# Both heads of a pair in one attention step, in 64 by 64 pieces of TensorE, and softmax denominators inverted on VectorE

## What was changed

A step is now one chunk of queries, one tile of 128 keys and both heads of the pair; a pair still has 40 steps, and they are planned two at a time. The scores of a step are four matmuls of 64 rows by 64 columns of TensorE, one for each head and half of the key tile; the zeros in `QZ` are gone (`QM`). The weighted values and the denominators are eight matmuls of 64 by 64: in the first part the lower 64 keys meet the values (bank 4) and the upper 64 keys meet ones (bank 5), in the second part the other way round, and the second part waits for the first to end. Bank 4 holds both heads' sums and bank 5 both heads' denominators. VectorE copies both banks to memory at the end of a chunk; for pairs 0 to 6 it then inverts the denominators with `reciprocal` in four pieces of 128 columns spread over the following steps, and multiplies. In pair 7 ScalarE still inverts them, once for both heads. ScalarE's exponential now covers exactly the columns that the tile needs (1024, 768, 512 or 256). There are six `pt` buffers where there were four, and the values follow the scores by four steps where it was three. GpSimd's fills of zeros and ones are gone.

```diff
--- before.py
+++ after.py
@@ -23,7 +23,7 @@
 NCH = S // TC
 EPS = 1e-5
 KB = 1024
-LAG = 3
+LAG = 4
 EARLY_PAIRS = 6
 WO_ORDER = [2, 3, 4, 5, 6, 7, 0, 1]
...
@@ -157,10 +157,11 @@
     xcl = at("xcl", [2, 2, TC], F32, R_W + 8 * KB)
     wst0 = at("wst0", [3, NM, 128], F32, R_V)
 
-    V = [at(f"V{i}", [16, 2, 192], BF16, R_V + 12 * KB * i) for i in range(2)]
-    QZ = [at(f"QZ{i}", [2, S], BF16, R_QK + 12 * KB * i) for i in range(2)]
-    KM = [at(f"KM{i}", [S], BF16, R_QK + 12 * KB * i + 8 * KB) for i in range(2)]
-    pt = at("pt", [4, 2, TC], BF16, R_PT)
+    V = [at(f"V{i}", [16, 2, 128], BF16, R_V + 12 * KB * i) for i in range(2)]
+    QM = [at(f"QM{i}", [S], BF16, R_QK + 12 * KB * i) for i in range(2)]
+    KM = [at(f"KM{i}", [S], BF16, R_QK + 12 * KB * i + 4 * KB) for i in range(2)]
+    pt = [at(f"pt{i}", [2, TC], BF16, R_PT + 2 * KB * i if i < 4 else R_QK + 2 * KB * i) for i in range(6)]
+    oacc = [at(f"oacc{i}", [TC], F32, R_V + 20 * KB + 2 * KB * i) for i in range(2)]
     wqk = at("wqk", [2, NM, 128], BF16, R_W)
     wvb = at("wvb", [NM, 256], BF16, R_W + 4 * KB)
...
@@ -386,15 +383,17 @@
 
 
 
-    ORDER = [(0, 0), (1, 0), (0, 1), (1, 1), (2, 0), (2, 1), (3, 0), (3, 1)]
-    ORDER7 = [(0, 0), (0, 1), (1, 0), (1, 1), (2, 0), (2, 1), (3, 0), (3, 1)]
-    steps = []
-    for p in range(NP):
-        for it, (c, h) in enumerate(ORDER7 if p == NP - 1 else ORDER):
-            for r in range(2 * c + 2):
-                steps.append((p, c, h, r, 2 * c + 2, 8 * p + it))
+    steps = [(p, c, kt) for p in range(NP) for c in range(NCH) for kt in range(4 * c + 4)]
     NS = len(steps)
     pair_end = {p: max(i for i in range(NS) if steps[i][0] == p) for p in range(NP)}
+
+    def first_key(i):
+        p, c, kt = steps[i]
+        return max(0, 128 * (kt - 4 * c))
+
+    def unit_end(i):
+        p, c, kt = steps[i]
+        return kt == 4 * c + 3
 
@@ -462,18 +461,17 @@
 
     def share(k):
 
-
         due = 0
-        for u in range(40):
-            p, c, h, r, n, it = steps[u]
-            last = steps[u - 4][3] == steps[u - 4][4] - 1
-            act = 1005 - 422 * (r == n - 1) + 1040 * last
-            lost = sum(128 * max(0, 2 * r + j - 4 * c) for j in range(2))
-            free = 1.6 * act - 2 * (1024 - lost) / 2.4
-            due += free
+        for u in range(0, 40, 2):
+            act, cols = 0, 0
+            for v in (u, u + 1):
+                act += 0.3 + 0.835e-3 * 2 * (TC - first_key(v))
+                j = 40 + v - LAG
+                cols += TC - first_key(v) + 2 * (TC - first_key(j))
+            due += max(0.2, 1.06 * act - cols / 2400 - 0.2)
             if u <= k:
                 part = due
-        return min(part / due * 40 / 39.5, 1)
+        return part / due
@@ -489,40 +487,54 @@
                 return
             acc += 1
 
-    for i in range(NS + LAG + 3):
+    for i in range(0, NS + LAG, 2):
+        js = [j for j in (i - LAG, i - LAG + 1) if j >= 0]
+        ends = [j for j in js if unit_end(j)]
         if i < NS:
-            p, c, h, r, n, it = steps[i]
+            p = steps[i][0]
             k = i - 40 * p
             if k == 0:
                 if win is not None:
                     pull(10 ** 6)
                 win, acc = (window(p) if p < NP - 1 else window7()), 0
-            if (p, k) in hooks:
-                do(*hooks[p, k])
-            if i == 1:
-                do("bound_out", 0, 5)
-            do("s", i)
+            for u in (k, k + 1):
+                if (p, u) in hooks:
+                    do(*hooks[p, u])
             if p == 0:
-                want = 3 if k == 0 else max(10, (k - 2) * 108 / 37)
+                want = 6 if k == 0 else max(10, (k - 1) * 108 / 37)
             elif p < NP - 1:
                 want = share(k) * (96 + 3)
             else:
-                want = 3 * k if k < 9 else 24 + (k - 8) * 6.6
+                want = 3 * k + 3 if k < 8 else 24 + (k - 7) * 6.6
+            do("s", i)
+        for j in ends:
+            if steps[j][0] == NP - 1:
+                do("ln", j)
+        if i == 0:
+            do("bound_out", 0, 5)
+        for j in js:
+            do("av_first", j)
+        if i < NS:
+            do("s", i + 1)
+        for j in js:
+            do("av_second", j)
+        for j in ends:
+            do("keep_out", j)
         for step in later.pop(i, []):
             do(*step)
-        j = i - LAG
-        if 0 <= j < NS:
-            tight = steps[j][3] == 0 and j > 0 and steps[j - 1][4] == 2 and i < NS
-            if tight:
-                pull(want)
-            do("av", j)
-            if steps[j][3] == steps[j][4] - 1:
-                later.setdefault(j + LAG + 1, []).append(("invert", j))
-                later.setdefault(j + LAG + 2, []).append(("multiply", j))
-        else:
-            tight = False
-        if i < NS and not tight:
+        for j in ends:
+            if steps[j][0] == NP - 1:
+                later.setdefault(i + 2, []).append(("invert", j))
+                later[i + 2].append(("multiply", j))
+            else:
+                for q in range(4):
+                    later.setdefault(i + 2 + 2 * q, []).append(("reciprocal", j, q))
+                later[i + 8].append(("multiply", j))
+        if i < NS:
             pull(want)
+    for i in sorted(later):
+        for step in later[i]:
+            do(*step)
...
@@ -869,37 +886,51 @@
                 else:
                     bank(2 * sl)
                     bank(2 * sl + 1)
-                for j in range(2):
-                    kt = 2 * r + j
-                    lo = max(0, 128 * (kt - 4 * c))
-                    mm = e.matmul(ps[:, 2 * sl + j, lo:TC], KM[s][:, 128 * kt:128 * (kt + 1)],
-                                  QZ[s][:, h, TC * c + lo:TC * (c + 1)], start=True, stop=True)
+                for h in range(2):
+                    rows = slice(64 * h, 64 * h + 64)
+                    for half in (0, 64):
+                        mm = e.matmul(ps[half:half + 64, 2 * sl + h, lo:TC],
+                                      KM[s][rows, 128 * kt + half:128 * kt + half + 64],
+                                      QM[s][rows, TC * c + lo:TC * (c + 1)], start=True, stop=True)
                 mm.then_inc(*s_mm.mark(i))
                 freed[2 * sl] = freed[2 * sl + 1] = exped, i
-            elif name == "av":
+            elif name in ("av_first", "av_second"):
                 i = a[0]
-                p, c, h, r, n, it = steps[i]
-                gr, pr = p // 2, p % 2
-                b = 4 + it % 2
-                if r == 0:
-                    bank(b)
-                w.wait_ge(*pt_made(i))
-                w.wait_ge(*v_dve.at((gr, 2 * r)))
-                w.wait_ge(*ones_set.at(gr % 2))
-                for j in range(2):
-                    kt = 2 * r + j
-                    lo = max(0, 128 * (kt - 4 * c))
-                    mm = e.matmul(ps[:, b, lo:TC], V[gr % 2][:, kt, pr, 64 * h:64 * h + 128], pt[:, i % 4, j, lo:TC],
-                                  start=(kt == 0), stop=(kt == 4 * c + 3), skip_group_check=True)
-                mm.then_inc(*av_mm.mark(i))
-                freed[b] = attn_dve, (p, c, h)
+                p, c, kt = steps[i]
+                gr, pr, lo = p // 2, p % 2, first_key(i)
+                second = name == "av_second"
+                if second:
+                    w.wait_ge(*av_half.at(i + 1 - i % 2))
+                else:
+                    if kt == 0:
+                        bank(4)
+                        bank(5)
+                    if i >= 2:
+                        w.wait_ge(*av_mm.at(i - i % 2 - 1))
+                    w.wait_ge(*pt_made(i))
+                    w.wait_ge(*v_dve.at((gr, kt - kt % 2)))
+                for half in (0, 64):
+                    rows = slice(half, half + 64)
+                    weighted = (half == 0) != second
+                    for h in range(2):
+                        if weighted:
+                            lhs = V[gr % 2][rows, kt, pr, 64 * h:64 * h + 64]
+                        else:
+                            lhs = blk2[rows, rows]
+                        mm = e.matmul(ps[64 * h:64 * h + 64, 4 if weighted else 5, lo:TC], lhs, pt[i % 6][rows, h, lo:TC],
+                                      start=(kt == 0 and not second), stop=(kt == 4 * c + 3 and second),
+                                      skip_group_check=True)
+                if second:
+                    mm.then_inc(*av_mm.mark(i))
+                elif i % 2:
+                    mm.then_inc(*av_half.mark(i))
+                freed[4], freed[5] = (out_kept, (p, c)), (den_ln if by_act(p) else den_kept, (p, c))
             elif name == "o":
                 c, m, k, b = a
                 if k == 0:
                     w.wait_ge(*wo_dve.at(m))
                     bank(b)
-                for h in range(2):
-                    w.wait_ge(*attn_dve.at((k, c, h)))
+                w.wait_ge(*attn_dve.at((k, c)))
...
@@ -1077,35 +1093,31 @@
```

(173 more changed lines are left out.)

13 lines of the change are left out of this document (5 added, 8 removed).

## The computation

```python
def ffn(x):      # twice: before and after attention
    P = einsum('bsd,dr->bsr', x, U1)                  # 1024 -> 256
    H = gelu(einsum('bsr,rf->bsf', P, V1) + b1)       # 256 -> 4096
    Q = einsum('bsf,fr->bsr', H, U2)                  # 4096 -> 256
    return einsum('bsr,rd->bsd', Q, V2) + b2          # 256 -> 1024

def attn(x):     # 16 heads of 64
    q, k, v = x @ Q_w + Q_b, x @ K_w + K_b, x @ V_w + V_b
    logits = einsum('bqhd,bkhd->bhqk', q, k) / 8
    logits = where(causal, -100000.0, logits)
    attn = einsum('bhqk,bkhd->bqhd', softmax(logits), v)
    return einsum('bqhd,hdm->bqm', attn, O_w) + O_b

x = x + 0.5 * ffn(layernorm(x))
x = x + attn(layernorm(x))
x = x + 0.5 * ffn(layernorm(x))
```

## Baseline

| | before |
| --- | --- |
| median of 3 timed runs | 838.05 us (837.37 to 838.32) |
| the profiled execution | 836.03 us, its span 834.4 us |
| PE busy, matmuls | 797.6 us (96%), 4175 |
| ACT busy | 639.5 us (77%) |
| DVE busy | 408.3 us (49%) |
| POOL busy | 191.5 us (23%) |
| granted TensorE clock, all 40 slices | 9 tenths or more |
| chain that ended last | PE 80%, ACT 7%, issue 4%, DVE 4%, DMA 4% |
| ACT Ln of a denominator, 64x512, mean | 591 ns |
| DVE query eviction, 64x512, and key eviction, 128x512, mean | 750 and 746 ns |
| DVE squares of a query half, 64x512, and of keys, 128x512, mean | 510 and 486 ns |

### Profiler output for the unedited kernel

The page is one execution under the profiler, slowest core; times in us unless marked ns, Lnnn a source line. Parts: engine busy times, 40 slices in busy tenths (PEclk is TensorE's granted clock), DMA queues, the critical chain, the costliest instruction groups (busy, mean ns, idle before and its releaser), DMA issues.

```text
span 834.4 us, 13715 instructions; the slowest of 8 cores (832.6 to 834.4 us)
## 1 busy us (share of the span) xinstructions
PE 797.6 (96%) x4175; PEld 383.2 (46%) x4175; DVE 408.3 (49%) x615; ACT 639.5 (77%) x820; POOL 191.5 (23%) x204
## 2 busy tenths in 40 slices
PE   7999999998899999999999999999899999999996
PEld 3334444443545445455454554644444444444442
DVE  3257687567554363543625546357333342335132
ACT  2766867477597999999999899998865657776763
POOL 0113170303312221322212322121114130032100
PEclk9999999999999999999999999999999999999999
DMA  8999200000303001120002110035300000202022
GB/s 257 307 326 302 98 1 1 1 2 0 114 1 103 0 2 24 41 76 28 2 8 57 58 45 1 1 127 190 114 1 1 1 26 1 76 26 76 26 102 101
DMA packets 17349, 56.81 MB, mean 68 GB/s; under 512 B 2048, under 2 KB 3456, under 8 KB 16768
## 3 DMA queue, kind: packets, MB, share of 16 engines
q1 hardware_dynamic: 17280, 55.94, 20.9%
HBM read 42.30 MB, written 13.63 MB: 67 GB/s over the span
## 4 chain that ended last, share of the span: by engine, by line
PE 80%; ACT 7%; issue 4%; DVE 4%; DMA 4%; POOL 0%; DVEq 0%; ACTq 0%; SPq 0%; POOLq 0%
PE ps L875 14%; PE ps L892 12%; PE ps L758 11%; PE ps L816 11%; PE ps L855 6%; PE ps L742 5%; PE ps L743 5%; PE ps L903 5%; ACT pt L1089 3%; DMA stg<-v 3%; PE ps L680 2%; PE ps L663 2%; PE ps L773 2%; PE ps L774 1%; ACT LR L1108 1%
## 5 line engine op out<-in xcount | busy, mean ns | idle before, releaser
L1089 ACT ACTIVATE pt<-ps,small 128x1024 bf16<-128x1024 f32 x320 | 318.7, 1025 | 56.0 <-PE ps L875 47.2
L995 ACT ACTIVATE hb<-ps,cols 128x512 bf16<-128x512 f32 x256 | 173.1, 686 | 75.0 <-PE ps L743 74.3
L875 PE MATMUL ps<-QZ,KM 128*128 128x512 bf16 (+3 forms) x640 | 169.8, 347 | 9.3 <-ACT pt L1089 7.5
L892 PE MATMUL ps<-pt,V 128*128 128x512 bf16 (+3 forms) x640 | 169.6, 347 | 1.3 <-POOL pt L1470 0.8
L1470 POOL TENSOR_TENSOR pt<-pt,cb 128x256 bf16<-128x256 bf16 x128 | 85.4, 679 | 328.7 <-ACT pt L1089 328.6
L816 PE MATMUL ps<-yb,wqk 128*128 128x512 bf16 x512 | 140.2, 379 | 2.7 <-DVE V L1350 1.2
L875 PEld LDWEIGHTS ps<-QZ,KM 128*128 128x128 bf16 x640 | 57.1, 97 | 77.3 <-issue 40.9
L892 PEld LDWEIGHTS ps<-pt,V 128*128 128x128 bf16 x640 | 60.1, 97 | 63.4 <-issue 4.2
L1359 DVE TENSOR_TENSOR attn<-ps,LR 64x512 bf16<-64x512 f32 x64 | 44.0, 688 | 70.9 <-ACT LR L1108 70.7
L758 PE MATMUL ps<-hb,u2b 128*128 128x512 bf16 x256 | 75.5, 379 | 1.9 <-ACT hb L995 1.6
L758 PE MATMUL ps<-hb,u2c 128*128 128x512 bf16 x256 | 75.4, 379 | 0.4 <-DVE qm L1180 0.2
(11 more groups left out here) (131 smaller groups left out, 873.0 us busy)
## 6 DMA issues: line engine op xcount, KB each, us to landing
x<-x SPq DMA_DIRECT2D x16, 512.0 KB, 13.2
out<-x SPq DMA_DIRECT2D x32, 256.0 KB, 2.0
stg<-u SPq DMA_DIRECT2D x10, 512.0 KB, 12.4
stg<-v SPq DMA_DIRECT2D x10, 512.0 KB, 12.2
wst<-wq SPq DMA_DIRECT2D x8, 512.0 KB, 4.7
wst<-wk SPq DMA_DIRECT2D x8, 512.0 KB, 4.1
wst<-wv SPq DMA_DIRECT2D x8, 512.0 KB, 8.0
wos<-wo SPq DMA_DIRECT2D x8, 512.0 KB, 4.2
```

The costliest lines, as they stand in the source:

```text
L875: mm = e.matmul(ps[:, 2 * sl + j, lo:TC], KM[s][:, 128 * kt:128 * (kt + 1)], QZ[s][:, h, TC * c + lo:TC * (c + 1)], start=True, stop=True)
L892: mm = e.matmul(ps[:, b, lo:TC], V[gr % 2][:, kt, pr, 64 * h:64 * h + 128], pt[:, i % 4, j, lo:TC], start=(kt == 0), stop=(kt == 4 * c + 3 ...
L995: e.activation(FFN[n][4][:, g % 4, :], ps[:, g % 3, :], AF.Gelu_apprx_tanh, bias=cols[:, C_B1 + fc:C_B1 + fc + 1]).then_inc(*gelu.mark((n, ...
L1089: e.activation(pt[:, i % 4, :, lo:TC], ps[:, 2 * (i % 2):2 * (i % 2) + 2, lo:TC], AF.Exp, bias=nbias[:, 2 * (p % 2) + h:2 * (p % 2) + h + ...
```

## A guess before measuring

TensorE was taken to bound the attention core; -7.25 + 5 + 1 + 1.5, less about 2 us of ScalarE waits, gave -1.8 us a pair, about -14 us over eight pairs: 823 us, range 797 to 848.

## On the chip

The edit cost 1.5% of the run time.

| | before | after |
| --- | --- | --- |
| median device time | 837.92 us (837.37 to 838.32) | 850.56 us (850.0 to 850.82) |
| ratio after / before | | 1.015 (95% interval 1.0133 to 1.0168) |
| span of the profiled execution, slowest core | 834.4 us | 848.7 us |
| PE busy, matmuls | 797.6 us (96%), 4175 | 801.9 us (94%), 6735 |
| ACT busy | 639.5 us (77%) | 547.8 us (65%) |

The forecast was 823 us with a range of 797 to 848, and faster. The kernel got 12.6 us slower.

What follows compares the result with a forecast made beforehand.

Steps and rivals of the forecast that it cites:

- Columns: Score matmuls on TensorE: four 64-by-64 pieces streaming together halve the scores' columns, taking 7.25 us a pair off the path.
- Changes of shape: TensorE's rounds: each array shape change waits for a drain, 0.12 to 0.14 us; two changes in twenty rounds, about 5 us a pair.
- The value parts wait for each other: Value matmuls on TensorE: the parts wait for each other, adding about 1 us a pair.
- Less waiting for ScalarE: Attention core: ScalarE loses about 10 us of work a pair, so waits on it shrink by about 2 us.
- Banks and VectorE: Chunk ends: single banks 4 and 5 wait for VectorE copies, about 1.5 us a pair; reciprocals near 1 us a piece.
- The unfavourable way: TensorE: 0.14 us drain every change, unhidden weight loads; pair 52.5 us, kernel 846 us; slower by over 0.2%: 0.28.

## Looking back

### Why the prediction was wrong

The main cause of the 12.6 us: the change takes 7.2 us of columns off each pair of heads, 58 us in all, and TensorE stands still for more than that. A pair is twenty rounds: two steps' scores and values in 64 by 64, then filler (projections and the like) in the whole array. The values of a round come in two parts, and the second waits for the first to end. With the waits between the two value parts taken away (each bank then belongs to one half of the rows, which repeats half of the products in place of the other half, at the same number of matmuls and columns), the kernel took 824.6 us in place of 850.6, beside 837.0 for the kernel before on the same chip (837.9 where the changed kernel was timed). These waits, about 25 us, turn a gain into a loss; the changes of array shape, 4.8 us a pair or some 38 us, had used up most of the gain before them.

- **Columns: right.** The prediction took 7.25 us a pair off the scores, from 29.0 us of attention columns. Starts in the trace give 7.2 (49.9 to 42.7 us a pair), and four 64 by 64 pieces share one stream as four of 128 by 32 did. The Trainium skill, "TensorEngine Tiling (Array Packing)", section "Key Properties", says that tiles operate independently; the trace agrees: 0.24 us from the first of four score matmuls to the next group.
- **Changes of shape: right.** The prediction put 0.12 to 0.14 us on each of 40 changes a pair, about 5 us. Measured: 0.118 us into 64 by 64 and 0.131 us out, 4.8 us a pair. With values in the whole array and scores in 64 by 64 the kernel took 825.8 us; with the scores in the whole array too, and so no change of shape in its rounds, it streamed 58 us more of columns and took only 10.7 us more (836.5 us). Both of these leave out part of the products. The same section of the Trainium skill says that changing the tiling mode drains TensorE; the trace agrees in that each change has its hole, though the next matmul starts 0.07 us ahead of the modelled end of the last one. A change from 64 by 64 to 128 by 64 showed the same 0.129 us.
- **The value parts wait for each other: the step that failed.** The prediction put about 1 us a pair on this, and gave no row for it. It is 3.2 us by the starts of the matmuls. In the kernel after, the last matmul of the first part starts at 409.64 us and lasts 0.38, and the second part starts 0.16 us after that end, at 410.18; the scores between them cover 0.21 us. That leaves 0.12 us for full pieces, in each round, and 0.17 to 0.28 us where the scores between are short. The kernel before has no such wait, so its rows could not give the 0.16 us. Before the first value part stands another 0.5 us a pair, 0.027 a time, that the prediction did not have; what it comes from stays open. The Trainium skill, "TensorEngine Tiling (Array Packing)", section "Gotcha 1: PSUM Pressure", says that different row tiles may not use one PSUM bank at the same time and that software must see to it; the waits of this kernel are that duty, and the kernel in which each bank belongs to one half of the rows was built without them.
- **Less waiting for ScalarE: the second step that failed.** It took off about 2 us a pair. ScalarE lost 11 us of work a pair (49.0 to 37.6), but the waits did not go: over 270 to 600 us the waits for its exponentials are 5.2 us before and 4.4 after, waits of 3.2 us for GpSimd's mask and 1.8 us for VectorE's copies came on top, and all other holes went from 2.7 to 3.5 us a pair on the slowest core and to 2.9 on core 7, which had neither the halt nor the half clock that the last section tells of. So the 2 us did not come.
- **Banks and VectorE: the reciprocal right, the banks too dear.** The prediction counted 1.5 us a pair for waits on single banks and estimated 1 us for a reciprocal of 128 columns. One takes 0.936 us. The waits that the profile puts down to the copies of the banks are 1.8 us in the six pairs' stretch, 0.3 us a pair. With ScalarE inverting all denominators the kernel took 842.25 us, so the reciprocals cost 7 us, some 3 us of it in pair 6 (56.0 to 52.9 us).
- **The unfavourable way.** The prediction named a longer drain and weight loads that don't hide behind twelve small matmuls a step, 846 us. Neither was seen: the changes cost 0.118 and 0.131 us, and with every wait between the parts gone, most groups of 128 to 512 columns followed each other within 0.003 us of their columns' time, weight loads included; the exceptions are the 0.027 us before a first value part and waits on other engines. The kernel did get slower, as in that sentence, but for another reason, so that its 846 us lies near the result is luck. Its 52.5 us for a pair also starts from a stretch of 51.6 us that is shorter than a pair, which takes 53.1 us.

Summed with the measured terms, a pair is -7.2 + 4.8 + 3.2 + 0.5 and 0.2 for the other waits, 1.5 us longer (53.1 to 54.6 us on core 7), where the forecast was 1.8 us shorter. Five such pairs are 7 us. The rest on that core: pair 6 got 1.4 us longer and pair 0 2.5 us shorter; pair 7 up to its last value matmul got 4.1 us longer (83.9 to 88.0 us), and took 83.9 us again in the kernel without the waits between the value parts. The attention core started 2.1 us later and the stretch behind it is 0.7 us longer; no run took these two apart.

### What to carry to other kernels

Small array pieces save columns, but the price is paid per round: count the changes of shape (about 0.12 to 0.13 us each here) and every place where TensorE waits for itself, and set them against the columns of one round. Where halves of the rows add to the same bank and the second half is made to wait for the first, it started here 0.16 us after that one's end, so enough work must stand between them, or each bank must belong to one half. Here the scores alone in 64 by 64, with values in the whole array, took 825.8 us beside 836.4 for the kernel before (in a form that left half of the value and denominator products out), so a change of two parts is worth pricing one by one. Of the kernels tried that compute the whole result none was faster than the one before; the nearest, with value parts of 128 rows by 64 columns and no wait between them, took 838.9 us beside 837.0.

### What was not expected of the hardware

With the filler of a round split in two, so that TensorE changes its shape twice as often, the kernel took 13 us more, where the new holes sum to 5.2 us a pair over seven pairs, 37 us. The holes before the first scores shrank meanwhile from 18.4 to 9.1 us in five pairs: here a hole in TensorE's queue was paid in full only where the round would not have waited for another engine anyway.

On one core of the kernel after, PE stood still for 2.06 us with nothing that the profile shows to wait for, and 0.4 us after it took up again its granted clock fell to half:

```profile
338.30 0.38 PE L920 MATMUL ps<-pt,cb 64*64 64x512 bf16 x1
340.73 0.40 PE L920 MATMUL ps<-pt,cb 64*64 64x512 bf16 x1 [2.06 <-issue]
```

```profile
338.50:341.00 2.50, 0.44 (x11) 0.26 (x9) 2.40 (x5) 1.11 (x1) 0.67 (x1) 1.00 0.15 54
341.10:344.50 3.40, 3.40 (x25) 0.73 (x20) 1.37 (x3) 0.90 (x1) 0.67 (x1) 0.50 0.02 5
```

The last but two column is the granted clock: 0.50 is 1.2 GHz where 1.00 is 2.4. The halt comes soon after a stretch (334.4 to 338.0 us) in which DMA moved 227 GB/s. This pair is about 3 us longer than on cores without it (57.9 us beside 54.6 to 55.2), which is why the mean of five pairs on this core, 55.2 us, is above the 54.6 of another. Such stretches at half clock inside the attention core stand in the records of some cores of the kernel after and of four of the five experiments with 64 by 64 scores (in the one with values in the whole array on all cores but core 0, which has a span of 817.9 us where the others have 821.8 to 824.1), and in none of the two kernels without such scores. Not each of them follows a halt like this one. What caused the halt was not tried, and the half clock was not isolated; the comparisons of whole kernels above include it.
